# Adding the rows of the last three expert tiles with one-hot products on TensorE instead of adding scatters

## The chip, the cores and the metric

The kernel runs on one core of one Trainium2 chip, launched once. The metric is the device time of one execution in microseconds (us); the span in the profile is the time from the first to the last instruction of one profiled execution, a little shorter than its device time.

## What is computed

Two transformer layers act on 32 sequences of 32 tokens (1024 tokens of 256 numbers, float32). The second layer ends in a mixture of experts, and the change lies there:

```python
top_vals, top_idx = jax.lax.top_k(probs, K)              # K = 4 of 16 experts
top_vals = top_vals / jnp.maximum(top_vals.sum(-1, keepdims=True), 1e-09)
comb = jnp.zeros((N, E), h.dtype).at[jnp.arange(N)[:, None], top_idx].add(top_vals)
y = jnp.einsum('eni,eih->enh', jax.nn.silu(g) * u, w_down)
routed = jnp.einsum('enh,ne->nh', y, comb)
shared = jax.nn.silu(h @ sh_gate) * (h @ sh_up) @ sh_down
sg = jax.nn.sigmoid(h @ sh_gate_w)
return (routed + sg * shared).reshape(orig)
```

So each token's result is the weighted sum of the rows that four experts give for it, plus a shared part and the residual.

## The kernel before

All of it is written by hand for the engines, with explicit semaphores; every engine runs its own list of instructions in the order of the code. Each float32 operand of a product is split into a rounded high part and a low part, and a product is three matmuls (high by high, high by low, low by high: `product`, line 1293).

The routed experts work on slots. GpSimd (POOL) scatters each token's row four times into a DRAM table, so that each expert's rows stand together, padded to tiles of 128 slots: `SLOT_TILES` = 47 tiles, numbered 0 to 46. A slot's row also holds the token's number in its last column, or a spare row's number where the slot is padding. SyncE (SP) loads one tile after another into a ring of four buffers (`load`, line 484). The loop over the tiles then runs on four engines with two tiles in flight:

- TensorE (loop at line 1647): turns the tile of step s+1, the gate and up products of tile s, turns the activation of tile s-1, and the down products of tile s-2 (`down_e`, line 1627). PSUM banks 0 and 1 hold gate and up, 2 and 3 the turned input, 4 and 5 the turned activation, 6 and 7 the result of 128 slots by 256 numbers.
- ScalarE (line 873): the high parts, silu, and `weigh` (line 844), which multiplies the result by the slot's weight `wd` into one of four buffers `y`.
- VectorE (DVE, line 1259): the low parts (`low_in`, `keep_actT`), the product of silu and up, and `pick_row` (line 1233), which finds the slot's weight and casts its token number to an integer `dest`.
- POOL: `send` (line 582), one indirect DMA per tile that adds the 128 rows of `y` to rows `dest` of one of three DRAM sums `sum_d`, by turns (tile s to sum s modulo 3). A send waits for its `y` and for the landing of the send three tiles earlier, which wrote the same sum:

```python
def send(s):
    pool.wait_ge(r_y, s + 1)
    if s >= SUMS:
        pool.wait_ge(r_sent[(s - SUMS) % RING], ring_count(s - SUMS))
    pool.indirect_dma_start(sum_d[s % SUMS], ...
                            compute_op=ALU.add).then_inc(r_sent[s % RING], 16)
```

Behind the last tiles, SP (line 495) waits for the landing of tile 44's send and loads that sum back whole (1 MB, line 500), then the same for tile 45; for tile 46's sum it issues four loads of 256 KB (line 503), one for each group of two token tiles (`BACK`). VectorE (line 1271) adds the first two sums to the residual `res` as they land (line 1275, 128 by 2048) and the third in four pieces (line 1279, 128 by 512), and SP stores each finished piece to the output (line 507). `link` sets a VectorE instruction's own semaphore and waits for it, so that the next one reads what it wrote.

Of the kernel before, what the change touches and what calls it, by code (L numbers as in the profile page):

```python
# [16 lines left out]
P = 128  # L17
# [24 lines left out]
ROW = D + 2 * TOPK + 1  # L42
PIPE0, RING, SUMS = 2, 4, 3

# [52 lines left out]
def program(nc, t):  # L97
    ctx = ExitStack()
    with ctx:
# [175 lines left out]
        assert after("dnB_hi0") <= zone_b and after("dnB_hi1") <= after("y")  # L275
        sums_in = sb("sums_in", [P, SUMS, TILES, D], at=zone_a)
        assert after("sums_in") <= zone_b
        bank = [ctx.enter_context(nc.psum_tensor(f"bank{i}", [P, 512], F32)) for i in range(8)]
# [17 lines left out]
        last_sum_loaded, sum_loaded = [*ld_x, ld_norm, ld_up], [ld_const, ld_gate]  # L296
        last_tile = [SLOT_TILES - SUMS + a for a in range(SUMS)]
        sum_zeroed, dest_ready = sem("sum_zeroed"), sem("dest_ready")
# [84 lines left out]
        def _(sp):  # L383
# [80 lines left out]
            sp.wait_ge(down_mm, 4)  # L464
            load_dnB(8, 16)
            for f in range(2, len(SHC)):
                sp.wait_ge(sgu_mm, 2 * f - 2)
                load_sgu(f)
                if f >= 4:
                    sp.wait_ge(sdn_f, f - 3)  # L470
                    load_sdn(f)
# [23 lines left out]
            for j, last_s in enumerate(last_tile):  # L495
                a = last_s % SUMS
                sp.wait_ge(r_sent[last_s % RING], ring_count(last_s))
                back = sum_d[a][0:TOK, :].rearrange("(t p) d -> p t d", p=P)
                if j < SUMS - 1:
                    sp.dma_start(sums_in[:, a], back).then_inc(sum_loaded[j], 16)  # L500
                else:
                    for g, (t0, t1) in enumerate(BACK):
                        sp.dma_start(sums_in[:, a, t0:t1], back[:, t0:t1]).then_inc(last_sum_loaded[g], 16)
            ot = t["out"].rearrange("(t p) d -> p t d", p=P)
# [7 lines left out]
        def _(pool):  # L512
# [77 lines left out]

            for s in range(SLOT_TILES):
                send(s)
# [3 lines left out]
        def _(act_e):  # L596
# [247 lines left out]
            def weigh(s):  # L844
# [5 lines left out]
                A(y[:, r, :], bank[6 + s % 2][:, 0:D], ACT.Copy, scale=wd[:, s:s + 1]).then_inc(r_y, 1)  # L850

            def keep_act(s):
                act_e.wait_ge(r_ta, s + 1)
                if s >= 2:
                    act_e.wait_ge(r_dn, s - 1)
                A(actT_h[:, s % 2], bank[4 + s % 2][:, 0:2 * P], ACT.Copy).then_inc(r_act_hi, 1)  # L856
# [16 lines left out]
            for s in range(SLOT_TILES + PIPE0):  # L873
                if s < SLOT_TILES - 1:
                    if s:
                        act_e.wait_ge(r_gu, s)
                    keep_in(s + 1)
                if s < SLOT_TILES:
                    if s:
                        act_e.wait_ge(r_act, s)  # L880
                    silu(s)
                if 1 <= s <= SLOT_TILES:
                    keep_act(s - 1)
                if s >= PIPE0:
                    weigh(s - PIPE0)


        @block.vector
        def _(dve):
# [343 lines left out]
            def pick_row(s):  # L1233

                r = s % RING
                dve.wait_ge(r_loaded[r], ring_count(s))
                V.scalar_tensor_tensor(pick[:, r], slot_rows[:, r, D + TOPK:D + 2 * TOPK], who_f[:, s:s + 1],
                                       slot_rows[:, r, D:D + TOPK], ALU.is_equal, ALU.mult, accum_out=wd[:, s:s + 1])
                V.tensor_copy(dest[:, s:s + 1], slot_rows[:, r, ROW - 1:ROW]).then_inc(r_wd, 1)

# [15 lines left out]
            for g in range(4):  # L1256
                dnA_low(g)
            low_in(0)
            for s in range(SLOT_TILES):
                if s < SLOT_TILES - 1:  # L1260
                    low_in(s + 1)
                mul(s)
                if s:
                    keep_actT(s - 1)
                pick_row(s)
            keep_actT(SLOT_TILES - 1)

            def tokens(sums, i, j):
                return sums[:, i:j].rearrange("p t d -> p (t d)")

            for j, last_s in enumerate(last_tile):
                a = last_s % SUMS
                if j < SUMS - 1:
                    dve.wait_ge(sum_loaded[j], 32)
                    link(V.tensor_tensor(tokens(res, 0, TILES), tokens(sums_in[:, a], 0, TILES), tokens(res, 0, TILES), ALU.add))
                else:
                    for g, (t0, t1) in enumerate(BACK):
                        dve.wait_ge(last_sum_loaded[g], 32)
                        V.tensor_tensor(tokens(res, t0, t1), tokens(sums_in[:, a], t0, t1), tokens(res, t0, t1),
                                        ALU.add).then_inc(out_ready, 1)  # L1280


        @block.tensor
        def _(pe):
# [342 lines left out]
            def down_e(s):  # L1627
                q = s % 2
                pe.wait_ge(r_actT, s + 1)
                if s >= 2:  # L1630
                    pe.wait_ge(r_y, s - 1)
                hi, lo, both = (w[:, bass.ds(experts[s], 1), :].rearrange("p a n -> p (a n)") for w in (dnA_h, dnA_l, dnB_r))
                product(bank[6 + q][:, 0:D], [(actT_h[:, q, 0:P], actT_l[:, q, 0:P], hi, lo)], stop=False)
# [13 lines left out]
            for s in range(SLOT_TILES + PIPE0):  # L1647
# [10 lines left out]
                if s >= PIPE0:  # L1658
# [3 lines left out]
                    down_e(s - PIPE0)  # L1662


# [35 lines left out]
```

## Time and profile before

| | us |
|---|---|
| three runs | 362.04, 363.3, 359.43; median 362.04 |
| the profiled execution | 360.9 |
| its span | 359.1 |
| TensorE busy in the span | 302.0 (84%) |
| VectorE busy | 240.5 (67%) |
| ScalarE busy | 200.9 (56%) |
| GpSimd busy | 151.8 (42%) |

Around the span lie 360.9 - 359.1 = 1.8 us. The shares are averages over the whole program: the stage in which the change lies is the last 30 us, and there the engines stand otherwise than these shares say. That stage is read from the rows further down.

### The profile page before, as it was taken

The numbers are of one execution on the slowest core, as the hardware profiler recorded it, in microseconds if no ns is written. First come the engines' busy times: TensorE is split into PE (matmuls) and PEld (weight loads), VectorE is DVE, ScalarE is ACT, GpSimd is POOL, SyncE is SP. The second block draws the span as 40 slices with busy tenths as digits, with TensorE's granted clock in tenths as the row PEclk, the third lists the DMA queues.
The fourth block names the chain that finished last, engine by engine and source line by source line (L and its number), as shares of the span: only waits on it lengthen the run. The fifth ranks groups of instructions, "written<-read, shape, count | busy, mean of one in ns | idle before, by whom it ended". The sixth has DMA issues, their size and how long they took to land.

```text
span 359.1 us, 6372 instructions
## 1 busy us (share of the span) xinstructions
PE 302.0 (84%) x1969; PEld 251.7 (70%) x1969; DVE 240.5 (67%) x657; ACT 200.9 (56%) x431; POOL 151.8 (42%) x120
## 2 busy tenths in 40 slices
PE   0699999888979999988899998369999999989600
PEld 0378655445547988978678888159999999989500
DVE  2498678889566467652697899937667676667325
ACT  1456778597565444235656594626666666656400
POOL 7600015136300044000037777605677777767710
PEclk9999999999989999999999999559999999999955
DMA  4399999000369300030024349325888888879597
GB/s 143 99 329 281 281 287 323 1 2 2 117 194 394 116 2 1 6 84 0 3 74 136 129 140 316 139 74 87 128 130 126 139 125 143 126 117 132 62 247 250
DMA packets 47131, 49.21 MB, mean 137 GB/s; under 512 B 5036, under 2 KB 45548, under 8 KB 47100
## 3 DMA queue, kind: packets, MB, share of 16 engines
q1 hardware_dynamic: 38540, 38.18, 34.9%
q0 software_dynamic: 8560, 10.64, 20.5%
q8 instruction: 17, 0.28, 0.3%
q14 instruction: 14, 0.11, 0.1%
HBM read 27.34 MB, written 21.47 MB: 136 GB/s over the span
## 4 chain that ended last, share of the span: by engine, by line
PE 42%; DVE 16%; DMA 13%; issue 10%; ACT 9%; POOL 8%; POOLq 0%; SPq 0%; DVEq 0%; ACTq 0%
PE bank L1293 32%; POOL slots_d L576 8%; DMA slot_rows<-slots_d 5%; DMA sum_d<-y,dest 3%; PE bank L1600 3%; DMA sums_in<-sum_d 2%; DVE kx L974 2%; DVE g_sb L1066 2%; ACT exd L664 2%; ACT up L652 1%; DMA wgath<-in_cond_w,cond_rows 1%; DMA slots_d<-rows,slot 1%; PE bank L1634 1%; PE bank L1635 1%; PE bank L1624 1%
## 5 line engine op out<-in xcount | busy, mean ns | idle before, releaser
L587 POOL DMA_INDIRECT sum_d<-y,dest x47 | 73.0, 1553 | 37.8 <-ACT y L850 15.3
L576 POOL DMA_INDIRECT slots_d<-rows,slot x32 | 36.1, 1128 | 11.7 <-issue 9.4
L1293 PE MATMUL bank<-e_gu_h,e_in_h 128*128 x94 | 35.2, 374 | 0.6 <-DVE e_in_l L1217 0.6
L528 POOL TENSOR_TENSOR ex<-ex,rtotal 128x512 f32<-128x512 f32 x8 | 8.4, 1048 | 56.3 <-DVE rtotal L995 56.3
L1293 PE MATMUL bank<-e_gu_h,e_in_l 128*128 x94 | 31.0, 330 | 0.0
L1293 PE MATMUL bank<-e_gu_l,e_in_h 128*128 x94 | 30.9, 329 | 0.0
L842 ACT ACTIVATE sil<-bank 128x176 f32<-128x176 f32 x47 | 14.9, 317 | 27.0 <-PE bank L1293 27.0
L1217 DVE TENSOR_TENSOR e_in_l<-bank,e_in_h 128x256 fp32r<-128x256 f32 x47 | 19.9, 423 | 13.7 <-ACT e_in_h L838 13.5
L1223 DVE TENSOR_TENSOR act<-sil,bank 128x128 f32<-128x128 f32 x47 | 13.5, 287 | 22.2 <-ACT sil L842 21.7
L850 ACT ACTIVATE y<-bank,wd 128x256 f32<-128x256 f32 x47 | 22.3, 474 | 8.7 <-PE bank L1635 8.7
L1600 PE MATMUL bank<-consts,slot_rows 128*128 128x128 f32 x94 | 19.2, 289 | 4.0 <-DMA slot_rows<-slots_d 4.0
L752 ACT ACTIVATE act_h<-g_sb 128x512 fp32r<-128x512 f32 x16 | 10.1, 632 | 21.5 <-DVE g_sb L1066 21.5
L1060 DVE TENSOR_TENSOR act_l<-g_sb,act_h 128x512 fp32r<-128x512 f32 x16 | 11.1, 694 | 16.4 <-ACT act_h L752 8.4
L838 ACT ACTIVATE e_in_h<-bank 128x256 fp32r<-128x256 f32 x47 | 17.8, 378 | 6.4 <-PE bank L1600 6.3
L1230 DVE TENSOR_TENSOR actT_l<-bank,actT_h 128x256 fp32r<-128x256 f32 x47 | 19.6, 417 | 0.4 <-ACT actT_h L856 0.4
L1293 PEld LDWEIGHTS bank<-e_gu_h,e_in_h 128*128 128x128 f32 x94 | 18.2, 194 | 1.0 <-issue 1.0
L1293 PE MATMUL bank<-wd_h,act_h 128*128 128x256 f32 x64 | 18.3, 285 | 0.4 <-ACT g_sb L758 0.4
L1293 PEld LDWEIGHTS bank<-e_gu_l,e_in_h 128*128 128x128 f32 x94 | 18.4, 195 | 0.0
L1293 PE MATMUL bank<-hT_h,sgu_h 128*128 128x512 f32 x44 | 17.6, 399 | 0.8 <-DVE s_g L1144 0.6
L1293 PEld LDWEIGHTS bank<-e_gu_h,e_in_l 128*128 128x128 f32 x94 | 18.2, 194 | 0.0
L1293 PE MATMUL bank<-wd_l,act_h 128*128 128x256 f32 x64 | 18.1, 283 | 0.0
L1293 PE MATMUL bank<-wd_h,act_l 128*128 128x256 f32 x64 | 18.1, 283 | 0.0
(275 smaller groups left out, 1018.6 us busy)
## 6 DMA issues: line engine op xcount, KB each, us to landing
slot_rows<-slots_d SPq DMA_DIRECT2D x47, 132.5 KB
e_gu<-in_e_gu SPq DMA_DIRECT2D x8, 704.0 KB, 10.3
slots_d<-fill SPq DMA_DIRECT2D x5, 1060.0 KB, 13.5
sum_d<-fill SPq DMA_DIRECT2D x3, 1152.0 KB, 14.4
dnA<-in_e_dn SPq DMA_DIRECT2D x2, 1024.0 KB, 8.4
sums_in<-sum_d SPq DMA_DIRECT2D x2, 1024.0 KB, 7.5
sgu<-in_s_gu SPq DMA_DIRECT2D x10, 128.0 KB, 2.3
res<-in_x SPq DMA_DIRECT2D x2, 512.0 KB, 4.0
```

The costliest lines, as they stand in the source:

```text
L576: pool.indirect_dma_start(slots_d, bass.IndirectOffsetOnAxis(slot[:, i * TOPK + k:i * TOPK + k + 1], 0), rows[:, i, :], None, bounds_check ...
L587: pool.indirect_dma_start(sum_d[s % SUMS], bass.IndirectOffsetOnAxis(dest[:, s:s + 1], 0), y[:, s % RING, :], None, bounds_check=TOK + P - ...
L752: A(act_h[:, i // 2, half(i % 2)], g_sb[:, i % 3, :], ACT.Copy).then_inc(act_hi, 1)
L838: A(e_in_h[:, s % 2], bank[2 + s % 2][:, 0:D].rearrange("p (k n) -> p k n", k=KC), ACT.Copy).then_inc(r_hi, 1)
L842: A(sil[:, s % 2], bank[s % 2][:, 0:IM], ACT.Silu).then_inc(r_sil, 1)
L850: A(y[:, r, :], bank[6 + s % 2][:, 0:D], ACT.Copy, scale=wd[:, s:s + 1]).then_inc(r_y, 1)
L1060: V.tensor_tensor(act_l[:, f % 2, half(i % 2)], g_sb[:, i % 3, :], act_h[:, f, half(i % 2)].bitcast(F32), ALU.subtract).then_inc(act_lo, 1)
L1217: V.tensor_tensor(e_in_l[:, q], bank[2 + q][:, 0:D].rearrange("p (k n) -> p k n", k=KC), e_in_h[:, q].bitcast(F32), ALU.subtract).then_inc ...
L1223: V.tensor_tensor(act[:, q, 0:P], sil[:, q, 0:P], bank[q][:, IM:IM + P], ALU.mult)
L1230: V.tensor_tensor(actT_l[:, q], bank[4 + q][:, 0:2 * P], actT_h[:, q].bitcast(F32), ALU.subtract).then_inc(r_actT, 1)
L1293: ins = MM(out, a_, b_, start=start and j == 0, stop=stop and j == len(parts) - 1, **kw)
L1600: ins = TR(bank[2 + s % 2][:, P * k:P * k + P], slot_rows[:, s % RING, P * k:P * k + P], I)
```

## The change

The rows of the last three tiles (44, 45 and 46, `LATE` = 3 tiles from `SENT` = 44 on) no longer go through DRAM. For each of them VectorE compares a row of the numbers 0 to 1023 (`ramp`, loaded once into all partitions) with the slot's token number: `hits`, 128 slots by 1024 tokens, holds a one where a slot belongs to a token. ScalarE writes the weighted result as a high part `y_h`, VectorE its low part `y_l`, and TensorE multiplies the transposed `hits` by both, for eight tiles of 128 tokens: 3 x 8 x 2 = 48 matmuls that add up in PSUM banks 0 to 3. VectorE adds these banks to `res`. POOL sends tiles 0 to 43 alone, and SP loads the three sums back behind the sends of tiles 41, 42 and 43; the pieces of the third also wait until the last gate and up product is done, since their buffer lies over the experts' weights.

```diff
+PIPE0, RING, SUMS, LATE = 2, 4, 3, 3
+SENT = SLOT_TILES - LATE
...
-        last_tile = [SLOT_TILES - SUMS + a for a in range(SUMS)]
+        last_tile = [SENT - SUMS + a for a in range(SUMS)]
...
             load_dnB(8, 16)
+            sp.dma_start(ramp[:], t["ramp_b"]).then_inc(ld_cond, 16)
...
             for j, last_s in enumerate(last_tile):
                 sp.wait_ge(r_sent[last_s % RING], ring_count(last_s))
...
+                    sp.wait_ge(r_gu, SLOT_TILES)
                     for g, (t0, t1) in enumerate(BACK):
...
-            for s in range(SLOT_TILES):
+            for s in range(SENT):
                 send(s)
...
+            def weigh_late(s):
+                act_e.wait_ge(r_dn, s + 1)
+                act_e.wait_ge(r_wd, s + 1)
+                A(y_h[:, s - SENT], bank[6 + s % 2][:, 0:D], ACT.Copy, scale=wd[:, s:s + 1]).then_inc(r_y, 1)
...
-                V.tensor_copy(dest[:, s:s + 1], slot_rows[:, r, ROW - 1:ROW]).then_inc(r_wd, 1)
+                if s >= SENT:
+                    V.tensor_scalar(hits[s - SENT][:], ramp[:], slot_rows[:, r, ROW - 1:ROW], None, ALU.is_equal).then_inc(r_wd, 1)
+                else:
+                    V.tensor_copy(dest[:, s:s + 1], slot_rows[:, r, ROW - 1:ROW]).then_inc(r_wd, 1)
+
+            def late_low(s):
+                j = s - SENT
+                dve.wait_ge(r_y, s + 1)
+                V.scalar_tensor_tensor(y_l[:, j], bank[6 + s % 2][:, 0:D], wd[:, s:s + 1], y_h[:, j].bitcast(F32),
+                                       ALU.mult, ALU.subtract).then_inc(r_lo, 1)
...
+            late_low(SENT)
             keep_actT(SLOT_TILES - 1)
+            late_low(SENT + 1)
+            late_low(SENT + 2)
...
+            for j in range(SUMS - 1):
+                dve.wait_ge(sum_loaded[j], 32)
+                link(V.tensor_tensor(tokens(res, 0, TILES), tokens(sums_in[j], 0, TILES), tokens(res, 0, TILES), ALU.add))
+            for g, (t0, t1) in enumerate(BACK):
+                dve.wait_ge(r_dn, SLOT_TILES + g + 1)
+                link(V.tensor_tensor(tokens(res, t0, t1), bank[g][:, :], tokens(res, t0, t1), ALU.add))
+                dve.wait_ge(last_sum_loaded[g], 32)
+                V.tensor_tensor(tokens(res, t0, t1), tokens(sums_in[SUMS - 1], t0, t1), tokens(res, t0, t1),
+                                ALU.add).then_inc(out_ready, 1)
...
                 if s >= 2:
                     pe.wait_ge(r_y, s - 1)
+                if s - 2 >= SENT:
+                    pe.wait_ge(r_lo, SLOT_TILES + s - 1 - SENT)
...
+            def to_tokens(s, i, part):
+                j = s - SENT
+                return MM(bank[i // 2][:, D * (i % 2):D * (i % 2) + D], hits[j][:, P * i:P * i + P], part[:, j],
+                          start=(s == SENT and part is y_h and i % 2 == 0), stop=(s == SLOT_TILES - 1 and part is y_l),
+                          skip_group_check=True)
+
+            pe.wait_ge(r_act, SLOT_TILES)
+            for s in range(SENT, SLOT_TILES):
+                pe.wait_ge(r_wd, s + 1)
+                pe.wait_ge(r_y, s + 1)
+                pe.wait_ge(r_lo, SLOT_TILES + s + 1 - SENT)
+                for i in range(TILES):
+                    to_tokens(s, i, y_h)
+                    ins = to_tokens(s, i, y_l)
+                    if s == SLOT_TILES - 1 and i % 2:
+                        ins.then_inc(r_dn, 1)
```

Left out above: the places of the new tiles in SBUF, each over data that is dead by then, and the new input `ramp` of 1024 numbers.

VectorE's list, from the weight of tile 46 (`pick,wd`) to the end, before the change:

```order
L1237 SCALAR_TENSOR_TENSOR pick,wd<-slot_rows,who_f 128x4
L1239 CAST dest<-slot_rows 128x1
L1230 TENSOR_TENSOR actT_l<-bank,actT_h 128x256
L1275 TENSOR_TENSOR res<-sums_in,res 128x2048 x2
L1279 TENSOR_TENSOR res<-sums_in,res 128x512 x4
```

The same piece of VectorE's list after the change, in which the three `sums_in` have names of their own:

```order
L1254 SCALAR_TENSOR_TENSOR pick,wd<-slot_rows,who_f 128x4
L1257 TENSOR_SCALAR hits_184<-ramp,slot_rows 128x1024
L1264 SCALAR_TENSOR_TENSOR y_l<-bank,wd,y_h 128x256
L1247 TENSOR_TENSOR actT_l<-bank,actT_h 128x256
L1264 SCALAR_TENSOR_TENSOR y_l<-bank,wd,y_h 128x256 x2
L1303 TENSOR_TENSOR res<-sums_in_179,res 128x2048
L1303 TENSOR_TENSOR res<-sums_in_180,res 128x2048
L1306 TENSOR_TENSOR res<-bank,res 128x512
L1308 TENSOR_TENSOR res<-sums_in_181,res 128x512
L1306 TENSOR_TENSOR res<-bank,res 128x512
L1308 TENSOR_TENSOR res<-sums_in_181,res 128x512
```

The last two rows come twice more. The final part has eight adds of 128 by 512 in place of four, each add of a bank stands ahead of the add of a sum's piece, and the one-hot row and the low part of tile 44 stand ahead of tile 46's last low part.

TensorE's list from the down products of tile 46 (`dnA`, `dnB`) to its end, after the change; before it, the list ended with the first four of these rows:

```order
L1322 MATMUL bank<-dnA_l,actT_h 128x256
L1322 MATMUL bank<-dnA_h,actT_l 128x256
L1665 MATMUL bank<-dnB_r,actT_h 128x256
L1666 MATMUL bank<-dnB_r,actT_l 128x256
L1697 MATMUL bank<-y_h,hits_182 128x256
L1697 MATMUL bank<-y_l,hits_182 128x256
```

The last two rows stand eight times for each of the three tiles, so all 48 new matmuls come behind the old end of TensorE's list.

## Rows read from the trace of the kernel before

**Rows 1.** The page: the span.

```profile
span 359.1 us, 6372 instructions
```

**Rows 2.** Chain of waits that ended last, from 327 us: start us, us, what.

```profile
333.13 3.64 DMA sum_d<-y,dest
...
339.31 3.80 DMA sum_d<-y,dest
...
343.12 8.30 DMA sums_in<-sum_d
...
355.74 0.60 DVE res L1279
```

**Rows 3.** Timeline of POOL from 331 us: start us, us, engine, line, operation [idle before].

```profile
331.13 1.55 POOL L587 DMA_INDIRECT sum_d<-y,dest  x1 [0.46 <-issue]
333.13 1.55 POOL L587 DMA_INDIRECT sum_d<-y,dest  x1 [0.46 <-DMA sum_d<-y,dest]
335.59 1.55 POOL L587 DMA_INDIRECT sum_d<-y,dest  x1 [0.91 <-DMA sum_d<-y,dest]
...
341.16 1.55 POOL L587 DMA_INDIRECT sum_d<-y,dest  x1 [0.30 <-issue]
```

**Rows 4.** Timeline of SP from 300 us.

```profile
341.34 2.16 SPq L500 DMA_DIRECT2D sums_in<-sum_d  x2
348.88 1.90 SPq L503 DMA_DIRECT2D sums_in<-sum_d  x4
```

**Rows 5.** Line 503 alone: its issues and the time to their landing.

```profile
L503 SPq DMA_DIRECT2D sums_in<-sum_d x4: 360/470/471, 348.9 to 350.3; - x4
...
DMA to landing us min/median/max: 3.2/3.9/4.4
```

**Rows 6.** Timeline of VectorE from 338.5 us.

```profile
348.07 2.29 DVE L1275 TENSOR_TENSOR res<-sums_in,res 128x2048 f32<-128x2048 f32 x1 [10.93 <-DMA sums_in<-sum_d]
351.52 2.29 DVE L1275 TENSOR_TENSOR res<-sums_in,res 128x2048 f32<-128x2048 f32 x1 [1.16 <-DMA sums_in<-sum_d]
353.85 2.50 DVE L1279 TENSOR_TENSOR res<-sums_in,res 128x512 f32<-128x512 f32 x4
```

**Rows 7.** Windows: us; each engine's busy time; granted clock, DMA share, GB/s.

```profile
165.00:170.00 5.00, 3.86 (x28) 3.40 (x28) 2.48 (x4) 3.26 (x6) 0.20 (x1) 1.00 0.00 0
338.00:341.40 3.40, 0.15 (x2) 0.00 (x0) 0.00 (x0) 0.47 (x1) 2.79 (x3) 0.99 0.62 70
341.40:344.00 2.60, 0.00 (x0) 0.00 (x0) 0.00 (x0) 0.00 (x0) 1.31 (x1) 0.50 0.72 92
344.00:351.43 7.43, 0.00 (x0) 0.00 (x0) 2.29 (x1) 0.00 (x0) 0.00 (x0) 0.50 1.04 324
```

**Rows 8.** Groups of VectorE by line and shape: count | busy us, mean ns.

```profile
L1066 DVE TENSOR_TENSOR g_sb<-g_sb,up 128x512 f32<-128x512 f32 x16 | 15.3, 956 | 0.8 <-ACT g_sb L758 0.6
L1243 DVE TENSOR_TENSOR dnA_l<-dnA,dnA_h 128x1024 fp32r<-128x1024 f32 x4 | 4.6, 1218 | 0.0
L1210 DVE SCALAR_TENSOR_TENSOR res<-bank,sgate,res 128x256 f32<-128x256 f32 x8 | 3.2, 475 | 0.0
L1072 DVE TENSOR_TENSOR res<-bank,res 128x512 f32<-128x512 f32 x4 | 2.8, 692 | 1.1 <-PE bank L1293 1.1
L1279 DVE TENSOR_TENSOR res<-sums_in,res 128x512 f32<-128x512 f32 x4 | 2.5, 685 | 0.0
```

**Rows 9.** Timeline of all engines, the end of the tile loop.

```profile
336.71 0.42 DVE L1230 TENSOR_TENSOR actT_l<-bank,actT_h 128x256 fp32r<-128x256 f32 x1 [0.41 <-ACT actT_h L856]
...
337.62 0.28 PE L1293 MATMUL bank<-dnA_h,actT_l 128*128 x1
...
337.74 0.29 PE L1634 MATMUL bank<-dnB_r,actT_h 96*128 x1
```

**Rows 10.** Timeline of TensorE at 239 us, at a granted clock of 0.50.

```profile
240.19 0.49 PE L1293 MATMUL bank<-e_gu_l,e_in_h 128*128 x1
240.48 0.49 PE L1293 MATMUL bank<-e_gu_h,e_in_l 128*128 x1
```

More of the change, by code:

```diff
@@ L42 @@
 ROW = D + 2 * TOPK + 1
-PIPE0, RING, SUMS = 2, 4, 3
+PIPE0, RING, SUMS, LATE = 2, 4, 3, 3
+SENT = SLOT_TILES - LATE
 BACK = ((0, 2), (2, 4), (4, 6), (6, 8))
@@ L275, in program @@
         assert after("dnB_hi0") <= zone_b and after("dnB_hi1") <= after("y")
-        sums_in = sb("sums_in", [P, SUMS, TILES, D], at=zone_a)
-        assert after("sums_in") <= zone_b
+        ramp = sb("ramp", [P, TOK])
+        sums_in = [sb(f"sums_in{j}", [P, TILES, D], at=at)
+                   for j, at in enumerate((h_at["sdn_h"][0], h_at["rows"][0], zone_a))]
+        assert after("sums_in0") <= h_at["dnB"][0] and after("sums_in1") <= after("rows")
+        hits = [sb(f"hits{j}", [P, TOK], F32R, at=at)
+                for j, at in enumerate((h_at["dnB_hi0"][0], h_at["lgx"][0], h_at["lgx"][0] + 4 * TOK))]
+        assert after("hits2") <= h_at["who_f"][0] and after("hits0") <= zone_b
+        y_h = sb("y_h", [P, LATE, D], F32R, at=after("sums_in2"))
+        y_l = sb("y_l", [P, LATE, D], F32R, at=after("y_h"))
+        assert after("y_l") <= after("e_gu")
         bank = [ctx.enter_context(nc.psum_tensor(f"bank{i}", [P, 512], F32)) for i in range(8)]
@@ L495, in _ @@
             for j, last_s in enumerate(last_tile):
-                a = last_s % SUMS
                 sp.wait_ge(r_sent[last_s % RING], ring_count(last_s))
-                back = sum_d[a][0:TOK, :].rearrange("(t p) d -> p t d", p=P)
+                back = sum_d[last_s % SUMS][0:TOK, :].rearrange("(t p) d -> p t d", p=P)
                 if j < SUMS - 1:
-                    sp.dma_start(sums_in[:, a], back).then_inc(sum_loaded[j], 16)
+                    sp.dma_start(sums_in[j][:], back).then_inc(sum_loaded[j], 16)
                 else:
+                    sp.wait_ge(r_gu, SLOT_TILES)
                     for g, (t0, t1) in enumerate(BACK):
-                        sp.dma_start(sums_in[:, a, t0:t1], back[:, t0:t1]).then_inc(last_sum_loaded[g], 16)
+                        sp.dma_start(sums_in[j][:, t0:t1], back[:, t0:t1]).then_inc(last_sum_loaded[g], 16)
             ot = t["out"].rearrange("(t p) d -> p t d", p=P)
@@ L883, in _ @@
                     keep_act(s - 1)
-                if s >= PIPE0:
+                if PIPE0 <= s < SENT + PIPE0:
                     weigh(s - PIPE0)
+                elif s >= SENT + PIPE0:
+                    weigh_late(s - PIPE0)
         @block.vector
@@ L1258, in _ @@
             low_in(0)
+            dve.wait_ge(ld_cond, 48)
             for s in range(SLOT_TILES):
@@ L1265, in _ @@
                 pick_row(s)
+            late_low(SENT)
             keep_actT(SLOT_TILES - 1)
+            late_low(SENT + 1)
+            late_low(SENT + 2)
             def tokens(sums, i, j):
                 return sums[:, i:j].rearrange("p t d -> p (t d)")
[L1271 to L1280, printed above, removed]
+            for j in range(SUMS - 1):
[7 more added lines that the diff above has]
+                                ALU.add).then_inc(out_ready, 1)
         @block.tensor
@@ L1685 @@
         "s_gu": _np.concatenate([a["L1_ffn_sh_gate"], a["L1_ffn_sh_up"]], axis=1), "s_dn": a["L1_ffn_sh_down"],
-        "consts": constants(), "pos": _np.arange(P, dtype=_np.float32).reshape(P, 1) % SEQ,
+        "ramp": _np.arange(TOK, dtype=_np.float32).reshape(1, TOK), "consts": constants(), "pos": _np.arange(P, dtype=_np.float32).reshape(P, 1) % SEQ,
     }
@@ L1694 @@
     t["cond_b"] = bass.AP(t["cond"].tensor, 0, [[TILES, 4], [0, SEQ], [1, TILES]])
+    t["ramp_b"] = bass.AP(t["ramp"].tensor, 0, [[0, P], [1, TOK]])
     t["adapter_b"] = bass.AP(t["adapter"].tensor, 0, [[0, P], [1, BATCH]])
```

## Prediction

> **What bounds the kernel now.** I read the page first, for the span of 359.1 us [rows 1], then the chain of waits, then the timelines of POOL, SP and VectorE behind it, and last the windows. The reader is to see that the last 20 us belong to the adding scatters and to what is read back from them. POOL issues a send for each tile; tile 46's row begins at 341.16 [rows 3], although TensorE's last product began at 337.87 or so: the next to last begins at 337.74 [rows 9]. The chain [rows 2] shows tile 42's send landing 3.64 after its row's start and tile 45's 3.80 after. SP issues the first load of a sum at 341.34 [rows 4], the second at 343.12, and this one takes 8.30 [rows 2]. The last send, which shares the DMA engines with these loads, lands only when SP goes on at 348.88 [rows 4], 7.72 after its row. VectorE meanwhile waits 10.93 and 1.16 [rows 6]; its second whole add begins at 351.52, its four last adds at 353.85, the last of these ends at 355.74 + 0.60 = 356.34 [rows 2]. The span ends 2.76 later, with the store. From 344.00 to 351.43 the DMA share is 1.04 at 324 GB/s [rows 7]: there the loads go as fast as the engines move bytes. So the end hangs on the second load, then on VectorE.
>
> **What the change takes away.** Three sends go, and the loads hang on tiles 41, 42 and 43 in place of 44, 45 and 46. The rows of these sends stand at 331.13, 333.13 and 335.59 [rows 3], and nothing ahead of them is touched but VectorE's first one-hot row (below). Tile 41 lands between 331.13 + 3.64 = 334.8 and the start of the row at 335.59, whose idle time a landing ended; I take 335.3. Tile 42 lands at 333.13 + 3.64 = 336.8. The second load then lands by two sums: the first load's issue to the second's landing took 351.43 - 341.34 = 10.09, so 335.3 + 10.1 = 345.4; or 336.8 + 8.3 = 345.1. I take 345.3 where it was 351.43. The first load took 348.07 - 341.34 = 6.7 to VectorE's add, so that add begins at 342.0 and ends at 344.3, ahead of the second landing. The second add runs from 345.4 to 345.4 + 2.29 = 347.7, where it ended at 353.81: 6.1 earlier.
>
> **What it adds behind that point.** VectorE has eight adds of 128 by 512 where it had four [the order of VectorE]. The four old ones take 2.50 together and 0.685 each [rows 6, 8], so they start (2.50 - 0.685) / 3 = 0.605 apart. The new ones read PSUM; the same operation at line 1072 takes 0.692 [rows 8]. Each is linked, so the next waits for its end; behind a linked add the gap is 353.85 - (351.52 + 2.29) = 0.04 [rows 6]. So one costs 0.73, four 2.93. Bounds: 4 x 0.605 = 2.4 if the link costs nothing, 4 x (0.956 + 0.04) = 4.0 at the dearest add of this shape, line 1066 [rows 8]; I take 2.93, since line 1072 is this very operation.
>
> That unlinked adds start 0.08 before the one ahead of them has ended is shown by rows 6 and 8. The Trainium skill, in VectorE: DVE Perf Modes, section The DRAIN you can't avoid, says that a next operation doesn't start until the pipeline is empty and that a semaphore after each one costs nothing extra; by it the four links would be free, the price 2.4, and the gain 0.5 larger. The trace doesn't agree on the first half, so the sum goes by rows.
>
> **Sum.** 6.1 earlier, 2.9 given back: 3.2 us. Against the profiled execution, 360.9 - 3.2 = 357.7, of which 355.9 are span. The median of the runs stands 1.1 above that execution; what will be measured is a median too, so I put all times on a base of 361.4, halfway. The forecast is 361.4 - 3.2 = 358.2.
>
> **Edits costed at nothing, and their cover.**
> - The one-hot rows: the trace has no compare of 128 by 1024. From below it is 0 more than the cast that it replaces; from above 1.22, the two-input operation of that width at line 1243 [rows 8]. Three of them and three low parts of 0.475 (line 1210, the nearest with PSUM in and a weight) are at most 3 x 1.22 + 3 x 0.475 = 5.1. VectorE's last row of the loop ends at 337.13 [rows 9]; 5.1 later is 342.2, and the first load lands at 342.0. I take half of it: hidden, and even the whole of it costs nothing, as the first add has 1.0 to spare ahead of the second landing.
> - They delay TensorE's down products of tile 46, which now wait for tile 44's low part: behind that wait stand only the 48 new products. Products of 256 columns start 337.74 - 337.62 = 0.12 apart [rows 9] at the full clock, so 48 take 5.8. From about 338.2, or 341.9 with 3.7 of delay in the worst case, they end between 344 and 347.7. VectorE asks for the last bank at 347.7 + 3 x (0.73 + 0.605) = 351.7. Cover: 4 us. TensorE's clock stood at 0.99 until 341.4 and at 0.50 (1.2 GHz) afterwards, with TensorE idle from 338.2 [rows 7]; now it works on. Should it fall, the 352-column products at 0.50 stand 0.29 apart [rows 10], by columns 0.215 for 256 (an estimate), 10.3 for all: 348.5, still hidden, and 0.5 late only in the worst case.
> - The third sum: were tile 43's landing as slow as the last send's, 335.59 + 7.72 = 343.3, its last piece would land (350.3 + 4.4) - 348.88 = 5.8 later [rows 4, 5], at 349.1. VectorE wants it at 347.7 + 4 x 0.73 + 3 x 0.605 = 352.4. Cover: 3.3.
> - `ramp` is 512 KB on SP's queue, behind line 460's loads; in that long pause the DMA share is 0.00 [rows 7]. The new wait of SP for the last gate and up product ends near 335, before tile 43 lands.
>
> **Rivals.**
> 1. The loads go quicker. From 341.40 to 344.00 only 92 GB/s moved, while a send still stood beside the first load [rows 7]. If two loads (2.10 MB) run at 324 GB/s, 6.5 us, after a start of 3.2 - 0.8 = 2.4 (the shortest landing of a 256 KB piece less its own bytes at that rate), the second lands at 335.3 + 8.9 = 344.2: 1.1 more, a gain of 4.3, 357.1. Against it: tiles 42 and 43 are on their way in just that time, as 45 and 46 were. Chance 0.20.
> 2. The second load is late. Tile 42's send is slowed as the last one was, to 333.13 + 7.72 = 340.9; the second load then takes 6.7, as the first one did alone, and lands at 347.6, 2.3 later: a gain of 0.9, 360.5. For it: one load did double a send's landing. Against it: tile 45's send, which had the first load beside it from 2.0 after its row on, took 3.80; tile 42's has it from 2.2 on. Chance 0.16. The Trainium skill speaks for this rival (DMA: Bandwidth & Descriptors, Queues, rings and completion order): each DMA engine takes turns between its queues, packet by packet, so a send would be slowed from the load's first packet on. The last send's 7.72 agrees with that, tile 45's 3.80 doesn't show it.
> 3. The other side: tile 43's send starves. Its row starts 0.3 behind the first load's issue and 1.2 ahead of the second's, so it meets both in full. Each us that it lands after 346.6 (343.3 and the cover of 3.3) is lost, and from 349.8 on the kernel is slower than before. If its landing doubles once more, 2 x 7.72 = 15.4, it is 351.0: 1.2 slower, 362.6. Against it: waiting for all of both loads, to 345.3, and then a whole 3.80 gives 349.1, still a gain of 0.7. Chance 0.06, a third of it with no more than that.
>
> That the change does not do what it says would show as sends of tiles 44 to 46; the order has none.
>
> **How the numbers follow.** The forecast has 0.58. Its own gain lies between 2.1 (dearest adds) and 4.2, and about 1% of 361.4, 3.6 us, is what a measurement of this kernel can tell from no change; a third of the forecast's chance (0.20) lies above that with the runs' own scatter, the rest (0.38) within. Rival 1 (0.20) is faster, rival 2 (0.16) within, rival 3 slower with 0.04, within with 0.02. Faster 0.40, same 0.56, slower 0.04. The range goes from rival 1 less the free links and some scatter, 357.1 - 0.5 - 0.8 = 355.8, to rival 2 and the same 0.8, 361.3.
>
> **What would show it.** Right: POOL's last row near 335.6; whole-sum loads issued at 335.3 and 336.8; the second add near 345.4; eight adds in 5.4; no wait of VectorE for TensorE; the span's end near 355.9. Wrong: the second load issued after 339 (rival 2), VectorE idle ahead of the last pieces (rival 3), or ahead of a bank (TensorE late).

## The result, and the profile after the change

| | before | after |
|---|---|---|
| median of 20 runs, us | 361.35 | 358.88 |
| lowest to highest | 358.07 to 363.7 | 356.38 to 363.19 |
| ratio, 95% interval | | 0.9945, 0.9918 to 0.9972 |
| span of the profiled execution | 359.1 | 358.3 |

The change makes the kernel 0.55% faster, 2.0 us, with an interval of 1.0 to 3.0: small, but clear of the noise. Here and below a ratio leaves out executions in a slower state, which the medians include (one of the 20 of after, three of e1's six, one of e4's six), so it is not the quotient of two medians. The two spans differ by only 0.8. The profiled execution of after reached tile 41's send 1.7 later than that of before (POOL's row at 332.85, not 331.13 [rows 3]). Eleven of the twelve other kernels below, whose code up to there is that of after, reach it anywhere from 331.05 to 333.01, and e7 at 335.27, so 1.7 is within the scatter of single executions. All times below are therefore also given from the start of that row, as "offsets", and the end's offset is called the tail: 359.10 - 331.13 = 27.97 before, 358.25 - 332.85 = 25.40 after, with the spans taken to two places.

The page, which answers to [rows 1]:

```profile
span 358.3 us, 6477 instructions
```

The chain of waits of after, from 327 us (start us, us, what), which answers to [rows 2]:

```profile
330.84 3.87 DMA sum_d<-y,dest
...
335.10 4.62 DMA sum_d<-y,dest
...
339.73 8.19 DMA sums_in<-sum_d
...
348.02 2.30 DVE res L1303
...
350.34 0.70 DVE res L1306
...
355.04 0.69 DVE res L1308
```

The end still hangs on the second whole-sum load and then on VectorE. The load's issue waits for tile 42's send (row at 335.10), where it waited for tile 45's.

POOL's timeline, which answers to [rows 3]: tiles 40 to 43, of which 43 is the last.

```profile
330.84 1.55 POOL L597 DMA_INDIRECT sum_d<-y,dest  x1 [0.44 <-DMA sum_d<-y,dest]
332.85 1.94 POOL L597 DMA_INDIRECT sum_d<-y,dest  x1 [0.45 <-issue]
335.10 1.89 POOL L597 DMA_INDIRECT sum_d<-y,dest  x1 [0.30 <-issue]
337.37 1.64 POOL L597 DMA_INDIRECT sum_d<-y,dest  x1 [0.38 <-issue]
```

The last three rows are 1.94, 1.89 and 1.64 long. Before, the rows of these same tiles were 1.55 each.

SP's timeline and line 513 alone, which answer to [rows 4, 5]:

```profile
336.98 3.13 SPq L509 DMA_DIRECT2D sums_in<-sum_d  x2
345.25 1.90 SPq L513 DMA_DIRECT2D sums_in<-sum_d  x4
...
DMA to landing us min/median/max: 3.3/4.0/4.6
```

VectorE's timeline, which answers to [rows 6]: the one-hot rows of line 1257, the low parts of line 1264, the adds.

```profile
333.96 0.75 DVE L1257 TENSOR_SCALAR hits<-ramp,slot_rows 128x1024 fp32r<-128x1024 f32 x1
336.15 0.75 DVE L1257 TENSOR_SCALAR hits<-ramp,slot_rows 128x1024 fp32r<-128x1024 f32 x1
337.93 0.99 DVE L1257 TENSOR_SCALAR hits<-ramp,slot_rows 128x1024 fp32r<-128x1024 f32 x1
...
341.19 0.48 DVE L1264 SCALAR_TENSOR_TENSOR y_l<-bank,wd,y_h 128x256 fp32r<-128x256 f32 x1 [1.16 <-ACT y_h L865]
344.51 2.29 DVE L1303 TENSOR_TENSOR res<-sums_in,res 128x2048 f32<-128x2048 f32 x1 [2.85 <-DMA sums_in<-sum_d]
348.02 2.29 DVE L1303 TENSOR_TENSOR res<-sums_in,res 128x2048 f32<-128x2048 f32 x1 [1.21 <-DMA sums_in<-sum_d]
350.34 0.69 DVE L1306 TENSOR_TENSOR res<-bank,res 128x512 f32<-128x512 f32 x1
351.07 0.69 DVE L1308 TENSOR_TENSOR res<-sums_in,res 128x512 f32<-128x512 f32 x1
351.68 0.68 DVE L1306 TENSOR_TENSOR res<-bank,res 128x512 f32<-128x512 f32 x1
...
355.04 0.69 DVE L1308 TENSOR_TENSOR res<-sums_in,res 128x512 f32<-128x512 f32 x1
```

VectorE's long wait of 10.93 ahead of the first whole add has shrunk to 2.85. Of the eight last adds none carries a bracket: no wait for TensorE, none for a piece.

TensorE's timeline, from tile 46's down products to its end, which answers to [rows 9]:

```profile
339.78 0.39 PE L1322 MATMUL bank<-dnA_h,actT_h 128*128 x1 [0.90 <-DVE actT_l L1247]
...
340.48 0.28 PE L1697 MATMUL bank<-y_h,hits 128*128 128x256 f32 x1
340.60 0.28 PE L1697 MATMUL bank<-y_l,hits 128*128 128x256 f32 x1
...
346.05 0.27 PE L1697 MATMUL bank<-y_l,hits 128*128 128x256 f32 x1
```

The windows (us; busy time of PE, PEld, DVE, ACT, POOL; granted clock, DMA share, GB/s), which answer to [rows 7]:

```profile
338.00:341.40 3.40, 2.50 (x19) 2.29 (x19) 2.24 (x7) 1.33 (x3) 1.00 (x1) 1.00 0.97 255
341.40:344.51 3.11, 3.11 (x29) 3.11 (x27) 0.27 (x1) 0.00 (x0) 0.00 (x0) 1.00 1.11 329
344.51:347.92 3.41, 1.81 (x16) 1.61 (x14) 2.29 (x1) 0.00 (x0) 0.00 (x0) 1.00 0.77 255
347.92:353.00 5.08, 0.00 (x0) 0.00 (x0) 4.88 (x5) 0.00 (x0) 0.00 (x0) 0.86 0.43 142
```

TensorE works until 346.3, through most of the time of the loads, at a granted clock of 1.00 (2.4 GHz); before, it stood idle then, at 0.50 (1.2 GHz). In the last 3.4 us ahead of the second landing the DMA share is 0.77 at 255 GB/s, where [rows 7] had 1.04 at 324 over 7.4 us.

### The profile page after: what moved, and what is told of

Read it like the earlier page. It is cut to its first block, busy times and chain, and to the rows that moved or that the text cites. A ratio compares the mean times of both kernels' runs of the same rounds, so it can differ in the third digit from the quotient of the medians.

```text
span 358.3 us, 6477 instructions
## 1 busy us (share of the span) xinstructions
PE 308.2 (86%) x2017; PEld 256.7 (72%) x2017; DVE 246.4 (69%) x664; ACT 201.2 (56%) x431; POOL 148.0 (41%) x117
## 4 chain that ended last, share of the span: by engine, by line
PE 37%; DVE 17%; DMA 16%; issue 11%; POOL 9%; ACT 9%; SPq 0%; POOLq 0%; DVEq 0%; ACTq 0%
PE bank L1322 29%; POOL slots_d L586 8%; DMA sum_d<-y,dest 7%; DMA slot_rows<-slots_d 4%; DMA sums_in<-sum_d 2%; PE bank L1629 2%; DVE kx L991 2%; DVE g_sb L1083 2%; ACT exd L674 2%; ACT up L662 1%; DMA consts<-in_consts 1%; POOL sum_d L597 1%; DMA slots_d<-rows,slot 1%; DMA wgath<-in_cond_w,cond_rows 1%; PE bank L1436 1%
## 5 line engine op out<-in xcount | busy, mean ns | idle before, releaser
L597 POOL DMA_INDIRECT sum_d<-y,dest x44 | 69.2, 1573 | 37.3 <-ACT y L860 16.9
L1240 DVE TENSOR_TENSOR act<-sil,bank 128x128 f32<-128x128 f32 x47 | 13.5, 288 | 21.6 <-ACT sil L852 21.5
L860 ACT ACTIVATE y<-bank,wd 128x256 f32<-128x256 f32 x44 | 20.9, 475 | 7.7 <-PE bank L1666 7.7
```

What stands on the lines that cost most here:

```text
L597: pool.indirect_dma_start(sum_d[s % SUMS], bass.IndirectOffsetOnAxis(dest[:, s:s + 1], 0), y[:, s % RING, :], None, bounds_check=TOK + P - ...
L1240: V.tensor_tensor(act[:, q, 0:P], sil[:, q, 0:P], bank[q][:, IM:IM + P], ALU.mult)
```

## The experiments

Offsets in us; the second landing is that of the second whole-sum load. Ratios are to the kernel before, timed on the same chip; where none stands, there was one execution.

| kernel | rows of tiles 41, 42, 43 | second load issued, landed | tail | median | ratio (95%) |
|---|---|---|---|---|---|
| before | 1.55 each | 11.99, 20.30 | 27.97 | 361.35 | |
| after | 1.94, 1.89, 1.64 | 6.88, 15.07 | 25.40 | 358.88 | 0.9945 (0.9918 to 0.9972) |
| e1, no bank adds | 1.98, 1.85, 1.64 | 6.13, 15.05 | 22.74 | 357.44 | 0.9842 (0.9741 to 0.9943) |
| e2, sends only | 1.55 each | 5.86, 13.72 | 21.40 | 356.28 | 0.9885 (0.9823 to 0.9946) |
| e3, one-hot rows behind | 1.55 each | 6.04, 14.41 | 24.75 | 359.05 | 0.9978 (0.9936 to 1.0019) |
| e4, bank adds between | 1.95, 1.98, 1.64 | 6.19, 14.90 | 23.00 | 356.49 | 0.9885 (0.9824 to 0.9946) |
| e5, both | 1.55 each | 5.95, 14.75 | 23.05 | 356.48 | 0.9851 (0.9801 to 0.9901) |
| e8, two-input one-hot rows | 1.55, 1.75, 1.74 | 6.36, 14.45 | 24.79 | 358.11 | |
| e9, after again | 1.55, 1.55, 1.64 | 5.94, 14.78 | 25.10 | 359.83 | |
| e10, e2 again | 1.55 each | 5.96, 14.17 | 21.86 | 354.89 | |
| e11, e5 again | 1.55 each | 5.96, 15.15 | 22.83 | 355.87 | |
| e12, one-hot rows only | 1.94, 1.85, 1.64 | 6.19, 13.82 | 21.50 | 354.35 | |

**e1: the four bank adds left out.** VectorE still waits for the late products.

```diff
                 dve.wait_ge(r_dn, SLOT_TILES + g + 1)
-                link(V.tensor_tensor(tokens(res, t0, t1), bank[g][:, :], tokens(res, t0, t1), ALU.add))
                 dve.wait_ge(last_sum_loaded[g], 32)
```

> The changed kernel without VectorE's four adds of the PSUM banks (VectorE still waits for the products; the rows of the last three tiles are missing in the output). 'Tail' is the time from the start of POOL's row for tile 41's send to the end of the span: 27.97 us before (359.1 - 331.13), 25.45 after (358.3 - 332.85). Theory A: the adds stand whole on the path behind the second load, 4 x 0.73 = 2.9: tail 22.5, time about 356.0 where the changed kernel has 358.9. Rival: the last pieces of the third sum land so late that VectorE would wait for them anyway: tail 24 or more, time 357.5 or more.

VectorE's timeline of e1:

```profile
347.24 2.29 DVE L1303 TENSOR_TENSOR res<-sums_in,res 128x2048 f32<-128x2048 f32 x1 [2.41 <-DMA sums_in<-sum_d]
349.57 2.50 DVE L1307 TENSOR_TENSOR res<-sums_in,res 128x512 f32<-128x512 f32 x4
```

The second landing has the offset that it has in after (15.05 and 15.07), and the tail is shorter by 2.7, against the profile of after, or 2.4, against e9. The adds' whole price stands on the path: the four last adds take 2.50 together, the eight took 355.73 - 350.34 = 5.39. That is 2.9 on VectorE; 0.25 of it doesn't show in the tail, since from VectorE's last add to the end it is 2.52 in after and 2.77 in e1. The expected tail was 22.5, and the rival's 24 or more did not come. The runs agree in sign; their interval is too wide for the size.

**e2: only the three sends gone.** One-hot rows, low parts, late products and bank adds are left out; ScalarE still writes `y_h`.

```diff
                 if s >= SENT:
-                    V.tensor_scalar(hits[s - SENT][:], ramp[:], slot_rows[:, r, ROW - 1:ROW], None, ALU.is_equal).then_inc(r_wd, 1)
+                    V.tensor_copy(dest[:, s:s + 1], slot_rows[:, r, ROW - 1:ROW]).then_inc(r_wd, 1)
...
-            late_low(SENT)
             keep_actT(SLOT_TILES - 1)
-            late_low(SENT + 1)
-            late_low(SENT + 2)
...
-                link(V.tensor_tensor(tokens(res, t0, t1), bank[g][:, :], tokens(res, t0, t1), ALU.add))
...
-                    to_tokens(s, i, y_h)
-                    ins = to_tokens(s, i, y_l)
```

> Only the three sends are gone: no one-hot rows (the old cast instead), no low parts, no products, no adds of banks; the rows of the last three tiles are missing in the output. Theory A (the one-hot rows on VectorE stretch POOL's rows of the sends, 1.94, 1.89 and 1.64 us against 1.55 before, and so delay tile 42's landing and the second load): POOL's rows are 1.55 again, tile 42 lands 5.6 to 6.0 after tile 41's row starts (6.87 in the changed kernel, 5.64 before), tail 21.6, time about 355.2. Rival B (the loads beside them delay the sends, the one-hot rows cost nothing): tile 42 lands at 6.9 as in the changed kernel, tail 22.5 as without the adds of banks, time 356.0.

The tail is 21.40, near the 21.6 by which leaving out sends is worth about 2 us each. But it is 1.34 below that of e1, which differs only by work costed at nothing. Since POOL's rows were stretched in e1 and 1.55 here, I took the one-hot rows beside them for the cause.

**e3: the one-hot rows behind POOL's last row.** The token numbers are copied aside (`warm`), the one-hot rows made behind tile 45's low part.

```diff
-                    V.tensor_scalar(hits[s - SENT][:], ramp[:], slot_rows[:, r, ROW - 1:ROW], None, ALU.is_equal).then_inc(r_wd, 1)
+                    V.tensor_copy(warm[:, s - SENT:s - SENT + 1], slot_rows[:, r, ROW - 1:ROW]).then_inc(r_wd, 1)
...
             late_low(SENT + 1)
+            for j in range(LATE):
+                dve.wait_ge(r_wd, SLOT_TILES)
+                V.tensor_scalar(hits[j][:], ramp[:], warm[:, j:j + 1], None, ALU.is_equal).then_inc(hit_ready, 1)
             late_low(SENT + 2)
...
             for s in range(SENT, SLOT_TILES):
+                pe.wait_ge(hit_ready, s + 1 - SENT)
```

> The changed kernel, but the three one-hot rows are made behind the last send: pick_row copies the token number of a late tile into a small buffer, and the compares follow the low part of tile 45. Theory A: POOL's rows of tiles 41 to 43 last 1.55 again, tile 42 lands 5.6 to 6.0 after tile 41's row starts, tail 24.6, time about 358.0. Rival B: tile 42 still lands at 6.9 and the tail stays 25.4, time 358.9.

VectorE's timeline of e3, the three one-hot rows in one line:

```profile
339.14 2.07 DVE L1299 TENSOR_SCALAR hits<-ramp,warm 128x1024 fp32r<-128x1024 f32 x3
```

POOL's rows are back at 1.55 and a one-hot row takes 0.69, which shows that the two had slowed each other. The tail, 24.75, is where it was expected, 0.35 to 0.65 below those of e9 and after. But the runs show no gain (359.05), and the second landing, 14.41, is still later than in e2. So the case wasn't closed.

**e4: the bank adds between the two whole sums**, unlinked but for the last.

```diff
             for j in range(SUMS - 1):
                 dve.wait_ge(sum_loaded[j], 32)
                 link(V.tensor_tensor(tokens(res, 0, TILES), tokens(sums_in[j], 0, TILES), tokens(res, 0, TILES), ALU.add))
+                if j == 0:
+                    for g, (t0, t1) in enumerate(BACK):
+                        dve.wait_ge(r_dn, SLOT_TILES + g + 1)
+                        ins = V.tensor_tensor(tokens(res, t0, t1), bank[g][:, :], tokens(res, t0, t1), ALU.add)
+                    link(ins)
             for g, (t0, t1) in enumerate(BACK):
-                dve.wait_ge(r_dn, SLOT_TILES + g + 1)
-                link(V.tensor_tensor(tokens(res, t0, t1), bank[g][:, :], tokens(res, t0, t1), ALU.add))
```

> The changed kernel with the four adds of banks moved ahead of the second whole sum, unlinked but for the last: they fill the 1.2 us in which VectorE waited for the second load. Theory A: first add ends at 13.95 after tile 41's row, four adds of 0.605 end at 16.5, the second add then begins 1.3 later than in the changed kernel, and four adds of 0.605 follow in place of eight: tail 25.45 + 1.3 - 2.9 = 23.9, time about 357.3. Rival: TensorE's products end too late for that place (a wait of VectorE for a bank), tail 25 or more.

VectorE's timeline of e4:

```profile
343.57 2.29 DVE L1303 TENSOR_TENSOR res<-sums_in,res 128x2048 f32<-128x2048 f32 x1 [1.63 <-DMA sums_in<-sum_d]
345.90 2.48 DVE L1307 TENSOR_TENSOR res<-bank,res 128x512 f32<-128x512 f32 x4
348.42 2.29 DVE L1303 TENSOR_TENSOR res<-sums_in,res 128x2048 f32<-128x2048 f32 x1
350.74 2.50 DVE L1311 TENSOR_TENSOR res<-sums_in,res 128x512 f32<-128x512 f32 x4
```

The adds now lie in the wait for the second load, and take 2.48 unlinked. The second whole add starts at 348.42, 0.51 behind the landing at 347.91: that is all that is left of the adds' price, and the tail is 23.00. It is faster than before by 0.5 to 1.8%.

**e5: e3 and e4 together.**

> One-hot rows behind the last send and the four adds of banks ahead of the second whole sum, together. 'Tail' is the time from the start of POOL's row for tile 41's send to the end of the span. Theory A, the two costs are apart and add up: tail 24.75 (one-hot rows behind) less the 2.4 that moving the adds gave (25.4 - 23.0) = 22.4, time about 356.0. Rival: with the one-hot rows later, TensorE's products end behind the place of the adds (a wait of VectorE for a bank), and the tail stays at 23.0, time 356.5.

VectorE's timeline of e5:

```profile
344.51 2.48 DVE L1311 TENSOR_TENSOR res<-bank,res 128x512 f32<-128x512 f32 x4
347.02 2.29 DVE L1307 TENSOR_TENSOR res<-sums_in,res 128x2048 f32<-128x2048 f32 x1
```

The tail is 23.05: the rival's 23.0, not 22.4, but not by the rival's mechanism, since no bank add waits for TensorE. The second whole add begins right behind the bank adds, at 347.02, 0.70 after its load landed at 346.32 (in e4 0.51). So in e4 and e5 VectorE's own list, which starts with the first load's landing, sets the end, and an earlier second landing couldn't have shown in the tail. What speaks against the stretched rows as the cause is the landing itself: with rows of 1.55 it is at 14.75, in e4 at 14.90. The median is that of e4.

**e6 and e7: two tiles and one in place of three** (`LATE`; the low parts stand behind the loop).

```diff
-PIPE0, RING, SUMS, LATE = 2, 4, 3, 3
+PIPE0, RING, SUMS, LATE = 2, 4, 3, 2
...
-            late_low(SENT)
             keep_actT(SLOT_TILES - 1)
-            late_low(SENT + 1)
-            late_low(SENT + 2)
+            for s in range(SENT, SLOT_TILES):
+                late_low(s)
```

> The changed kernel with two late tiles in place of three (tiles 45 and 46; the sums hang on tiles 42 to 44). Theory A: each late tile takes away the spacing of a send (rows of before: 1.9 to 2.5) and costs about 0.45 (one-hot row, low part), and the adds of banks cost 2.7 whatever the number: gain 4.3 - 0.9 - 2.7 = 0.7, tail 27.2 from tile 41's row (27.97 before), time about 0.7 under before, same by the verdict. Rival, the gain goes with the number of tiles: two thirds of 2.5, tail 26.3, 1.7 under before.

> The changed kernel with one late tile (tile 46; the sums hang on tiles 43 to 45). Theory A: gain 1.9 - 0.45 - 2.7 = -1.25: tail 29.2, 1.2 slower than before. Rival, the gain goes with the number of tiles: a third of 2.5, tail 27.1, 0.8 under before.

e6 took 361.41 beside 361.5 of the kernel before, ratio 0.9998 (0.9968 to 1.0029), with a tail of 27.29; e7, with `LATE` = 1, took 363.51, ratio 1.0059 (1.0031 to 1.0088), tail 29.31. Theory A's tails (27.2 and 29.2) came, the rival's (26.3 and 27.1) did not. With three tiles the change brings -2.0, with two 0, with one +2.1, each to about 1. So by the runs a tile is worth about 2, and what doesn't depend on their number costs about 4 (by the tails 3.3): it takes two tiles to pay for it.

**e8: the one-hot rows as a two-input operation**, 1.22 each in place of 0.75.

```diff
-                    V.tensor_scalar(hits[s - SENT][:], ramp[:], slot_rows[:, r, ROW - 1:ROW], None, ALU.is_equal).then_inc(r_wd, 1)
+                    V.tensor_tensor(hits[s - SENT][:], ramp[:], slot_rows[:, r, ROW - 1:ROW].broadcast_to([P, TOK]), ALU.is_equal).then_inc(r_wd, 1)
```

> The changed kernel, but the one-hot rows are made by an operation with two inputs (the token number spread along the row) in place of one with a number per partition; it should last about 1.2 us in place of 0.75 (1218 ns for a two-input row of 1024 in the kernel before). Theory A1, whatever reads SBUF in two streams on VectorE crosses with POOL's work for a send: POOL's rows of tiles 41 and 42 last 1.9 us or more. Rival A2, only the fast one-input form does: they last 1.55 again. The Trainium skill (GPSIMD Engine Reference, 1. Specifications) names both forms as those that contend with GpSimd for SBUF; by it A1 holds.

A miss for the expected 1.9: the longer operation stretches two of POOL's rows, by 0.2 each, and the first not at all. Longer one-hot rows did not make the tail longer either (24.79).

**e9 to e11: after, e2 and e5 once more**, for the scatter of one execution.

> The changed kernel once more, for the scatter of single executions. If the late issue of the second load in its first profile (6.9 us after the start of tile 41's row on POOL, against 6.1 to 6.2 in the two kernels with the same sends) belongs to that execution alone, it is now issued 6.1 to 6.4 after that row and the end comes 24.7 to 25.1 after it; if it belongs to the kernel, it is again 6.8 or more and the end 25.3 or more. POOL's rows of tiles 41 to 43 are 1.8 to 2.0, 1.8 to 1.9 and 1.6 long in both cases.

> The kernel without one-hot rows, low parts, late products and bank adds once more (the rows of the last three tiles are missing in the output). If its early second landing (13.7 us after tile 41's row, against 14.4 to 15.1 in all kernels with one-hot work) belongs to the kernel, it is again 13.5 to 14.0; if such landings scatter by a us from one execution to the next, it lies anywhere from 13.7 to 15.

> One-hot rows behind the sends and bank adds between the two whole sums, once more. Its POOL rows are all 1.55, and yet the second load landed 14.75 after tile 41's row. If it was scatter, the landing is now nearer to 13.7, and the end 22 to 22.5 after that row instead of 23.05; if the late work on VectorE and TensorE slows the loads even without crossing a row of POOL, it is again 14.4 to 14.8 and the end 22.7 to 23.1.

POOL's timeline and the one-hot rows of VectorE in e9:

```profile
332.92 1.55 POOL L597 DMA_INDIRECT sum_d<-y,dest  x1 [0.48 <-issue]
335.00 1.55 POOL L597 DMA_INDIRECT sum_d<-y,dest  x1 [0.53 <-DMA sum_d<-y,dest]
337.61 1.64 POOL L597 DMA_INDIRECT sum_d<-y,dest  x1 [1.06 <-issue]
...
334.11 0.85 DVE L1257 TENSOR_SCALAR hits<-ramp,slot_rows 128x1024 fp32r<-128x1024 f32 x1
336.40 0.75 DVE L1257 TENSOR_SCALAR hits<-ramp,slot_rows 128x1024 fp32r<-128x1024 f32 x1
```

This misses the rows that were expected (1.8 to 2.0): in the same kernel two of them are not stretched at all: a one-hot row that begins 1.11 into POOL's row, as in after, stretches it to 1.94; one that begins 1.19 into it is itself 0.10 longer than the next and leaves POOL's row alone. The late issue at 6.88 belonged to the first execution alone (now 5.94). And yet the second landing, 14.78, and the tail, 25.10, have moved little. e11, with unstretched rows, has the load land at 15.15, the latest of all and later than the 14.8 that was expected at most. e10 moved from 13.72 to 14.17, which is scatter: without it 14.0 at most was expected.

**e12: e2 with the one-hot rows put back** where the change has them.

```diff
                 if s >= SENT:
-                    V.tensor_copy(dest[:, s:s + 1], slot_rows[:, r, ROW - 1:ROW]).then_inc(r_wd, 1)
+                    V.tensor_scalar(hits[s - SENT][:], ramp[:], slot_rows[:, r, ROW - 1:ROW], None, ALU.is_equal).then_inc(r_wd, 1)
```

> The kernel that only leaves the last three tiles out, with the three one-hot rows put back where the change has them, but no low parts, late products or bank adds (the rows of the last three tiles are missing in the output). If the one-hot rows beside POOL's rows are the whole of the cost of the added work ahead of the adds, these rows are 1.95, 1.85 and 1.6 long, the second load lands 14.9 to 15.1 after tile 41's row and the end comes 22.5 to 22.8 after it; if a good part is the late products and low parts, the rows are as long, but the load lands 13.9 to 14.4 and the end comes 21.6 to 22.1 after that row.

POOL's timeline of e12:

```profile
331.05 1.94 POOL L597 DMA_INDIRECT sum_d<-y,dest  x1 [0.45 <-issue]
333.30 1.85 POOL L597 DMA_INDIRECT sum_d<-y,dest  x1 [0.30 <-issue]
335.54 1.64 POOL L597 DMA_INDIRECT sum_d<-y,dest  x1 [0.39 <-issue]
```

Its windows, the second of them the last 3.5 us ahead of the second landing:

```profile
338.00:341.41 3.41, 0.42 (x4) 0.21 (x2) 0.00 (x0) 0.47 (x1) 0.00 (x0) 0.83 1.08 303
341.41:344.87 3.46, 0.00 (x0) 0.00 (x0) 2.29 (x1) 0.00 (x0) 0.00 (x0) 0.50 1.07 371
```

This fells my theory. The rows are stretched as in after, and the load lands at 13.82 with a tail of 21.50, as if the one-hot rows weren't there. What makes the load late is in the rest: the low parts or the 48 late products (`y_h` is written in e2 and e12 too). In the eight profiles that have them the load lands at 14.41 to 15.15, 14.82 in the mean; in the three that don't, at 13.72 to 14.17, 13.90 in the mean.

## Why the prediction was right

The forecast was 358.2, the measurement 358.88; from the base of 361.4 it gave a gain of 3.2, and 2.0 came (1.0 to 3.0). In the profiles the tail is 2.6 (first execution) or 2.9 (e9) shorter. Point by point, absolute times of the prediction turned into offsets by taking off 331.13:

- **The sends: right, and a little more than predicted.** e2, e10 and e12 have a mean tail of 21.59, 6.4 below the 27.97 of before. The prediction had 6.1 for this.
- **The second landing: the mis-sized step.** It was put at 345.3, an offset of 14.17, and lands at 15.07 and 14.78. Measured as 20.30 - 15.07 and 20.30 - 14.78, the term of 6.1 is 5.2 to 5.5. The working held for the kernel without late work (13.90 in the mean); what failed is "Edits costed at nothing": the prediction gave the late products cover on TensorE and VectorE and did not ask what they do to the loads. The difference of means, 14.82 - 13.90, is 0.9; by tails, e1's 22.74 less 21.59, it is 1.15. The prediction's 14.17 was made of an issue at 5.67 and 8.5 to the landing. After has 6.88 and 8.19, e9 5.94 and 8.84, so single executions come to the same lateness in two ways; in the means it is mostly the load, 8.64 with late work and 7.90 without. One reading in the working was wrong and did no harm: the idle time ahead of the row at 335.59 bounds tile 40's landing and not tile 41's, since `send` waits for the send three tiles earlier. The first load was issued at 4.13 and 3.88, where 4.17 was taken.
- **The bank adds: right.** Predicted 2.93 and eight adds in 5.4; measured 5.39 for the eight, and 2.4 to 2.7 for leaving the four out. The links are not free: in e4 the four take 2.48 without them. The section of the Trainium skill that was cited for free links (VectorE: DVE Perf Modes, The DRAIN you can't avoid) says too that a next operation that isn't held starts earlier, so the overlap of unlinked adds doesn't speak against it; that a semaphore costs nothing extra does not hold here (adds start 0.73 apart with a link, 0.60 without).
- **The one-hot rows: right on the end, wrong on the way.** Each took 0.75 to 0.99, between the bounds. "Nothing ahead of them is touched but VectorE's first one-hot row" did not hold for POOL's rows, which became up to 0.4 longer; in e12's one profile this reaches neither landing nor end.
- **The late products: right in their own time.** 0.12 apart, from 340.48 to 346.05, and the last bank was wanted at 354.33; the clock stayed at 1.00.
- **The third sum: right.** Its loads are issued 345.25 - 337.37 = 7.88 after tile 43's row (predicted 7.72), the last piece is on time.

So the account by tails is: 6.4 for the sends, less 1.15 for the late work, less 2.5 for the adds (25.25, the mean of after and e9, less 22.74): 2.7. The runs' 2.0 has 2.7 inside its interval. That the forecast comes so near is in part luck: the sends gave 0.3 more and the adds cost 0.4 less than the sum has it, which makes up for over half of the 1.15 that it left out, and the base of 361.4, halfway between one execution and a median of three, happened to meet the median of 20. Two terms follow from no row that the prediction names: the upper end of 4.2 for its own gain (free links give 6.1 - 2.4 = 3.7) and the 0.8 of scatter in the range.

**Rivals.** The first (loads quicker, landing at an offset of 13.07) falls: no profile has one below 13.72. The second has its sign, a late landing, but not its mechanism: tile 42's send takes 6.88 - 2.25 = 4.6 and 5.94 - 2.08 = 3.9, not 7.72, and the landing is 0.6 to 0.9 late, not 2.3. What it held to be for it, that one load doubled the last send's landing, was a misreading: that send stood beside both loads. The rule of the Trainium skill that was cited for it (DMA: Bandwidth & Descriptors, Queues, rings and completion order: DMA engines take turns between queues) isn't tested at tile 42: in after, that send had moved 0.10 of its 0.13 MB before the first load's bytes began to move at 338.4. Tile 43's send, with both loads beside it, took 7.9, which agrees with the rule. The third rival falls: no wait of VectorE for a piece.

**Open.** Which part of the late work delays the second load was not tried apart. Less traffic is not the common cause. Ahead of the second landing of after the DMA share falls for half a us to 0.21 at 57 GB/s, and over the last 3.4 us it is 0.77 (0.76 in e8); but in e1 and e4, whose loads land as late (15.05 and 14.90), it is 1.02 and 1.03 there, like the 1.07 of e12. Windows from the first load's issue to the second landing, and what the loads' queue moved in them (packets, MB, share of 16 engines), first e1, then e12:

```profile
336.43:347.15 10.72, 8.10 (x63) 7.26 (x61) 5.63 (x11) 1.96 (x5) 1.64 (x1) 1.00 0.95 280
q1 hardware_dynamic: 2721, 2.72, 76.4%
335.28:344.87 9.59, 2.49 (x15) 1.63 (x14) 4.43 (x8) 2.02 (x5) 1.64 (x1) 0.76 0.98 280
q1 hardware_dynamic: 2413, 2.42, 78.0%
```

Both moved 280 GB/s, so e1's engines were not slower. By the second landing e1's loads had moved 2.72 MB and e12's 2.42, of which the two whole sums are 2.10: in e1 0.3 MB more of the third sum came ahead of the second sum's last bytes. What held these back is open.

All eight profiles with late products show a packet of code of 16 KB in the loads' time; of the three without, only e10 does, and it has the latest landing of these (14.17). In after it is this row of the DMA queues from 343 to 346 us:

```profile
q8 instruction: 1, 0.02, 2.0%
```

That is one engine for 0.96 us (2.0% of 16 engines and 3 us), about as long as the delay. It points to code loading as a part of it; three profiles without late products are too few to show it.

## What to carry to other kernels

Work that replaces a transfer at the end of a kernel is hidden only while the engine that finishes the result is still waiting; put it into that wait (e4: the same adds, 2.1 to 2.4 us less tail), not behind it. A change with a fixed price and a gain per tile has a break-even: here two tiles, so try the size of the change as well as the change. A stretched instruction is not yet a cost: put it back alone into the kernel without the rest (e12) before it is made the cause.

## What the runs showed of the hardware that was not expected

- A one-input operation of 128 by 1024 on VectorE and an indirect send on POOL slow each other. POOL's row goes from 1.55 to 1.94, or VectorE's from 0.69 (e3, away from the sends) to 0.99. The Trainium skill, GPSIMD Engine Reference, section 1. Specifications, says that GpSimd's SBUF interfaces are shared with VectorE, with contention for instructions in a two-port mode or with two SBUF inputs. The traces show contention for the one-input operation, at 0.69 the faster form (that it runs in a two-port mode no trace shows); the two-input one of 1.22 (e8) stretched two rows by 0.2 only and one not at all.
- Linked and unlinked adds of 128 by 512 last the same 0.69, but unlinked ones start (2.48 - 0.685) / 3 = 0.60 apart, and linked ones 0.73 (350.34 to 351.07).
- The second of two loads of 1 MB from DRAM into SBUF landed 0.9 later in the mean in the eight profiles with low parts and late products beside it than in the three without. That the DMA engines move less meanwhile is not the reason in all of them (e1 and e12 both 280 GB/s); the cause is open.
